# Scales of a quantised feed-forward network computed on GpSimd instead of VectorE, with a new instruction order

## What was changed

Three things. First, the scales of gate and up (columns 4 and 5), the lower bound of the product's scale (column 2) and the scale of the result (column 7) leave VectorE: `scale_sums` and `scale_result` compute them on GpSimd. Second, the first tile's result is no longer finished by one VectorE instruction: ScalarE scales it (`scale_down(0)`) and GpSimd adds the residual (`add_residual(0)`), as was done for the next three. Third, the lists of calls of all four compute engines have a new order.

```diff
         xm = sb("xm", [P, 2, C])
         xqT = sb("xqT", [P, 2, CC, P], BF16)
-        ffn = sb("ffn", [P, TILES - 1, C])
+        ffn = sb("ffn", [P, TILES, C])
         xq_cls = sb("xq_cls", [P, CC, 2 * QR - 1], BF16)
         g_diag = sb("g_diag", [P, P])
...
                                  vg[g, :, bs, :]).then_inc(vb_loaded[1 + half], 16)
             for k, t in enumerate(ORDER[:-1]):
-                sp.wait_ge(*((added, k) if k else (out_ready, 1)))
+                sp.wait_ge(added, k + 1)
                 if t == 0:
                     sp.dma_start(out[:, 0:1, :].rearrange("b s c -> s b c"),
...
             transpose_probs(3, (pT_ready, 2))
             gate_up(0)
-            transpose_probs(4, (pT_ready, 3))
-            transpose_xq(1, (sg_ready, 1))
             mix(3)
+            transpose_xq(1, (sg_ready, 1))
+            transpose_probs(4, (pT_ready, 3))
             gate_up(1)
-            mix(4)
-            transpose_xq(2, (sg_ready, 3))
             attend_out(3, (h1_ready, 3))
+            transpose_xq(2, (sg_ready, 3))
+            mix(4)
             gate_up(2)
+            transpose_g2(0, (pT_ready, 4))
             attend_out(4, (h1_ready, 4))
             spread_largest(2)
+            down(0, (oT_ready, 8))
             transpose_xq(3, (sg_ready, 5))
-            transpose_g2(0, (pT_ready, 4))
-            gate_up(3)
             transpose_g2(1, (g2T_ready, 2))
-            transpose_g2(2, (h1_ready, 5))
-            down(0, (oT_ready, 8))
+            gate_up(3)
             transpose_xq(4, (sg_ready, 7))
             gate_up(4)
             down(1, (oT_ready, 8))
+            transpose_g2(2, (h1_ready, 5))
             transpose_g2(3, (g2T_ready, 4))
             down(2, (h1_ready, 5))
-            down(3, (out_ready, 1))
+            down(3, (down_read, 1))
             transpose_last_g2(0)
             transpose_last_g2(1)
             transpose_last_g2(2)
             transpose_last_g2(3)
-            down(4, (down_read, 1))
+            down(4, (down_read, 2))
         @block.vector
...
                                              apply_absolute_value=True))
                 dve.wait_ge(rstd2_ready, k + 1)
-                r, least = rstd[0:n, t, 1, 2:3], rstd[0:n, t, 1, 3:4]
+                least = rstd[0:n, t, 1, 3:4]
                 link(nc.vector.tensor_scalar(z[:, 1:2], z[:, 0:1], 1.0 / QMAX, least, ALU.mult, ALU.max))
...
                                         ALU.mult, ALU.add).then_inc(xq_ready, 1)
-                nc.vector.scalar_tensor_tensor(out=z[:, 4:6], in0=z[:, 1:2].broadcast_to([n, 2]), scalar=r,
-                                               in1=wm[0:n, 0:2], op0=ALU.mult, op1=ALU.mult)\
-                    .then_inc(scale1_ready, 1)
-                nc.vector.scalar_tensor_tensor(out=z[:, 2:3], in0=z[:, 3:4], scalar=least,
-                                               in1=wscale[0:n, 1:2], op0=ALU.mult, op1=ALU.mult)\
-                    .then_inc(least2_ready, 1)
             def gate_product(k):
...
                 n = P
                 z = q1[0:n, t, :]
-                z5 = z[:, 5:6]
-                dve.wait_ge(scale1_ready, k + 1)
                 dve.wait_ge(least2_ready, k + 1)
                 dve.wait_ge(g2_ready, 2 * k + 2)
...
                 nc.vector.reciprocal(z[:, 3:4], z[:, 6:7]).then_inc(scale2_ready, 1)
-                nc.vector.scalar_tensor_tensor(out=z[:, 7:8], in0=z[:, 6:7], scalar=z5,
-                                               in1=wm[0:n, 2:3], op0=ALU.mult, op1=ALU.mult)\
-                    .then_inc(dequant_ready, 1)
             def last_product():
                 k, t, n = TILES, ORDER[TILES], P
                 z = q1[:, t, :]
-                z5 = z[:, 5:6]
                 dve.wait_ge(lifted, 6 + 2 * k - 2)
-                dve.wait_ge(scale1_ready, k + 1)
                 dve.wait_ge(least2_ready, k + 1)
                 m = z[:, 6:7]
...
                 nc.vector.reciprocal(z[:, 3:4], m).then_inc(scale2_ready, 1)
-                link(nc.vector.scalar_tensor_tensor(out=z[:, 7:8], in0=m, scalar=z5,
-                                                    in1=wm[0:n, 2:3], op0=ALU.mult, op1=ALU.mult))
             def lift_last(j):
...
                 t = ORDER[k]
                 n = rows(t)
-                if k < TILES:
-                    dve.wait_ge(dequant_ready, k + 1)
+                dve.wait_ge(dequant_ready, k + 1)
                 dve.wait_ge(d_psum, k + 1)
                 nc.vector.scalar_tensor_tensor(out=o_sb[0:n, t, :], in0=bank[DOWN_BANK[k]][0:n, 0:C],
...
             variance(1)
             add_pos(2)
-            spread(2)
             mean_shift(1)
+            spread(2)
             variance(2)
             add_pos(3)
+            mean_shift(2)
             spread(3)
             variance(3)
-            mean_shift(2)
-            add_pos(4)
-            mean_shift(3)
             copy_yT_lo(1)
+            add_pos(4)
             copy_yT_lo(2)
-            copy_yT_lo(3)
+            spread(4)
+            mean_shift(3)
+            variance(4)
+            rotate(0)
             dve.wait_ge(kc_psum, 1)
             nc.vector.tensor_copy(vT[:, :, :], bank[1][:, 0:2 * QR:QR].unsqueeze(2).broadcast_to([P, 2, P]))\
                 .then_inc(vT_ready, 1)
-            spread(4)
-            variance(4)
+            mean_shift(4)
             nc.vector.tensor_copy(kr[:, :, :, 0], bank[1][:, 2 * QR:P:QR].unsqueeze(2)
                                   .broadcast_to([P, 2, B // 2])).then_inc(kc_copied, 1)
-            rotate(0)
             rotate(1)
-            mean_shift(4)
             rotate(2)
+            copy_yT_lo(3)
+            copy_yT_lo(4)
             rotate(3)
             sum_wo(1)
-            copy_yT_lo(4)
             rotate(4)
             sum_wo(2)
...
             nc.vector.tensor_scalar(wm[:, :], bank[7][:, 0:3], 1.0 / (C * INNER), 1e-5,
                                     ALU.mult, ALU.max).then_inc(wm_ready, 1)
+            mask_scores(2)
             dve.wait_ge(wm_ready, 1)
             nc.vector.reciprocal(wscale[:, :], wm[:, :]).then_inc(wscale_ready, 1)
-            rotate(6)
             sum_exps(1)
-            mask_scores(2)
+            rotate(6)
             rotate(7)
             sum_exps(2)
             rotate(8)
-            rotate(9)
             clip(0, 0)
+            rotate(9)
             clip(0, 1)
             norm2(0)
...
             gate_product(0)
             norm2(2)
-            gate_product(1)
             product_scale(0)
+            gate_product(1)
+            clip(2, 0)
             product_scale(1)
             norm2(3)
             gate_product(2)
-            clip(2, 0)
             largest_of_class(2)
             clip(2, 1)
...
             norm2(4)
             gate_product(3)
-            finish(0)
             product_scale(3)
             last_product()
...
                 act.wait_ge(dequant_ready, k + 1)
                 act.wait_ge(d_psum, k + 1)
-                nc.scalar.activation(ffn[0:n, k - 1, :], bank[DOWN_BANK[k]][0:n, 0:C], ACT.Identity,
+                nc.scalar.activation(ffn[0:n, k, :], bank[DOWN_BANK[k]][0:n, 0:C], ACT.Identity,
                                      scale=q1[0:n, ORDER[k], 7:8]).then_inc(down_read, 1)
...
             act.wait_ge(abs_done, 3)
             lift_weights(0, 0)
-            round_weights(0, 0)
+            lift_weights(0, 1)
             exps(2)
             copy_pT(1)
-            lift_weights(0, 1)
+            round_weights(0, 0)
             copy_oT(1)
             copy_pT(2)
-            round_weights(0, 1)
             lift_weights(1, 0)
+            round_weights(0, 1)
             round_weights(1, 0)
             copy_oT(2)
...
             round_weights(1, 1)
             exps(3)
-            copy_xqT(0)
             exps(4)
+            copy_xqT(0)
             nc.scalar.activation(ahead[:, :], mask_sb[:, 0:1], ACT.Silu)
             copy_pT(3)
-            lift_weights(2, 0)
             silu(0)
-            copy_pT(4)
+            lift_weights(2, 0)
             copy_xqT(1)
             copy_oT(3)
+            copy_pT(4)
+            round_weights(2, 0)
             silu(1)
             lift_weights(2, 1)
-            copy_oT(4)
-            copy_xqT(2)
             lift_product(0)
-            round_weights(2, 0)
+            copy_xqT(2)
+            copy_oT(4)
+            round_weights(2, 1)
             silu(2)
+            copy_g2T(0)
             lift_product(1)
-            round_weights(2, 1)
+            scale_down(0)
             copy_xqT(3)
             lift_product(2)
-            copy_g2T(0)
             silu(3)
             copy_xqT(4)
...
             copy_g2T(2)
             copy_g2T(3)
-            scale_down(2)
             lift_last(1)
             lift_last(3)
+            scale_down(2)
             scale_down(3)
             copy_last_g2T(1)
             copy_last_g2T(3)
-            act.wait_ge(out_ready, 2)
+            act.wait_ge(out_ready, 1)
```

(126 more changed lines are left out.)

## The computation

```python
h = patches @ W.T + b + pos_emb                 # 32 images x 16 patches, 256 wide
h = concat([cls_tok, h], axis=1)                # 17 tokens an image
h = h + attention(layernorm(h))                 # 16 query heads, 4 key/value heads, causal
def act_quant(x):
    scale = 127.0 / clip(max(abs(x), axis=-1), 1e-5)
    return clip(round(x * scale), -128, 127) / scale
def weight_quant(w):
    scale = 1.0 / clip(mean(abs(w)), 1e-5)
    return clip(round(w * scale), -1, 1) / scale
bitlinear = lambda x, w: act_quant(x) @ weight_quant(w).T
x = layernorm(h)
h = h + bitlinear(silu(bitlinear(x, w_gate)) * bitlinear(x, w_up), w_down)   # 256 -> 1024 -> 256
```

## The kernel as it stood

| | |
|---|---|
| median of 3 runs | 89.49 us (88.98 to 89.77) |
| the profiled execution | 89.06 us, its span 87.2 us |
| granted TensorE clock, mean | 0.996 |
| busy, share of the span | TensorE 89%, VectorE 73%, ScalarE 71%, GpSimd 54% |
| chain that ended last, by engine | TensorE 25%, VectorE 24%, DMA 20%, issue 9%, DMA queue of SyncE 8%, GpSimd 7%, ScalarE 2% |

### Its profile

One profiled execution on the slowest core, in us unless ns is written; L12 is line 12 of the kernel. 1 busy time (PEld: TensorE's weight loads), 2 busy tenths in 40 slices (PEclk: granted clock), 3 DMA queues, 4 the chain that ended last, 5 costly groups with the idle time before them and its releaser, 6 DMA issues.

```text
span 87.2 us, 2271 instructions
## 1 busy us (share of the span) xinstructions
PE 78.0 (89%) x852; PEld 63.9 (73%) x852; DVE 63.4 (73%) x178; ACT 61.5 (71%) x101; POOL 47.0 (54%) x64
## 2 busy tenths in 40 slices
PE   5999999999997999999999999799999697948920
PEld 5988787799996988997889873749878444525700
DVE  1310079579979998795948988989998798999420
ACT  2302056887978929997988899989798185996900
POOL 7935978999997822299943364130157030044600
PEclk9999999999999999999999999999999999999998
DMA  2989999999623200560000000000000000010242
GB/s 34 339 315 399 417 421 429 421 421 421 275 95 136 77 11 13 128 117 9 0 0 8 0 0 0 4 8 0 8 0 0 0 0 4 5 55 0 69 63 71
DMA packets 5985, 10.40 MB, mean 119 GB/s; under 512 B 2868, under 2 KB 4182, under 8 KB 5462
## 3 DMA queue, kind: packets, MB, share of 16 engines
q1 hardware_dynamic: 5692, 10.05, 32.0%
q10 hardware_dynamic: 282, 0.20, 0.8%
HBM read 9.17 MB, written 1.08 MB: 118 GB/s over the span
## 4 chain that ended last, share of the span: by engine, by line
PE 25%; DVE 24%; DMA 20%; issue 9%; SPq 8%; POOL 7%; ACT 2%; DVEq 0%; POOLq 0%
DMA wo_sb<-in_wo 20%; PE bank L345 8%; POOL rstd L1198 4%; PE bank L410 4%; DVE q L783 4%; PE bank L503 3%; SPq L240 3%; DVE g L759 3%; PE bank L362 3%; DVE stats L718 2%; SPq L245 1%; POOL g2q L1261 1%; PE bank L392 1%; DVE h_sb L706 1%; PE bank L489 1%
## 5 line engine op out<-in xcount | busy, mean ns | idle before, releaser
L410 PE MATMUL bank<-wo_sb,oT 128*128 128x256 f32 x64 | 14.8, 383 | 0.2 <-ACT oT L1012 0.2
L410 PEld LDWEIGHTS bank<-wo_sb,oT 128*128 128x128 f32 x64 | 11.8, 190 | 2.1 <-issue 0.4
L1198 POOL TENSOR_TENSOR rstd<-rstd,mhalf 128x2 f32<-128x2 f32 (+2 forms) x10 | 6.5, 648 | 9.4 <-DVE rstd L720 7.2
L512 PE MATMUL bank<-xw_sb 128*128 128x256 f32 x48 | 11.2, 387 | 0.0
L512 PEld LDWEIGHTS bank<-xw_sb 128*128 128x128 f32 x48 | 9.1, 196 | 1.5 <-DMA xw_sb<-in_xw 0.4
L1261 POOL TENSOR_SCALAR g2q<-rc 128x512 bf16<-128x512 f32 x6 | 3.7, 622 | 10.4 <-ACT rc L1063 10.2
L658 DVE TENSOR_TENSOR rc<-bank,tab_sb 128x512 f32<-128x512 f32 x10 | 6.8, 682 | 1.3 <-POOL qr L1216 1.0
L1216 POOL TENSOR_TENSOR qr<-rc,rs 128x256 f32<-128x256 f32 x8 | 6.4, 804 | 1.3 <-DVE rs L658 1.0
L1216 POOL TENSOR_TENSOR qr<-rs,rc 128x256 f32<-128x256 f32 x8 | 7.0, 877 | 0.0
L979 ACT COPY kb<-kr 32x544 f32<-32x544 f32 x8 | 5.3, 666 | 2.2 <-DVE kr L672 2.1
L658 DVE TENSOR_TENSOR rs<-bank,tab_sb 128x512 f32<-128x512 f32 x10 | 6.8, 678 | 0.0
(11 more groups left out here) (154 smaller groups left out, 208.8 us busy)
## 6 DMA issues: line engine op xcount, KB each, us to landing
xw_sb<-in_xw SPq DMA_DIRECT2D x6, 384.0 KB, 5.6
wq_sb<-in_wq SPq DMA_DIRECT2D x2, 512.0 KB, 8.4
raw_gate<-in_w_gate SPq DMA_DIRECT2D x1, 1024.0 KB, 10.1
raw_up<-in_w_up SPq DMA_DIRECT2D x1, 1024.0 KB, 12.1
raw_down<-in_w_down SPq DMA_DIRECT2D x1, 1024.0 KB, 14.1
wo_sb<-in_wo SPq DMA_DIRECT2D x1, 1024.0 KB, 17.7
wvk_sb<-in_wvk SPq DMA_DIRECT2D x1, 512.0 KB, 7.5
v_scratch<-v_sb SPq DMA_DIRECT2D x4, 128.0 KB
```

The lines of the kernel that those rows point to most:

```text
L410: last = nc.tensor.matmul(bank[7][:, 0:C], oT[:, t % 2, k // R, k % R, :], wo_sb[:, k // R, k % R, :], start=k == 0, stop=k == 2 * R - 1)
L512: last = nc.tensor.matmul(bank[t - 1][:, 0:C], xw_sb[:, c, tcols(t)], xw_sb[:, c, TOK:TOK + C], start=c == 0, stop=c == FC - 1)
L1198: nc.gpsimd.tensor_tensor(rstd[0:n, t, i, 1 + i:2 + 2 * i], rstd[0:n, t, i, 0:1 + i], mhalf[0:n, 0:1 + i], ALU.pow).then_inc(done, 1)
```

## Timing with the edit

New time over old: 0.9904, so faster.

| | before | after |
|---|---|---|
| median, 14 runs each | 88.98 us (88.63 to 89.77) | 88.43 us (87.60 to 88.99) |
| ratio, with its 95% interval | | 0.9904 (0.9874 to 0.9934) |
| the profiled execution, its span | 89.06 us, 87.2 us | 88.84 us, 87.0 us |
| busy: TensorE, VectorE, ScalarE, GpSimd | 89, 73, 71, 54% | 90, 69, 71, 61% |

The ratio is taken over the executions in the fast state alone and is not the quotient of the two medians, which is 0.994. So the change is faster by 0.55 us by the medians and by 0.96%, some 0.85 us, by the ratio: inside the range given and well short of the 2 us of the likeliest case.

The account below looks back on a forecast made before the run. VectorE was taken to set the pace from 45 to about 80 us. About 2.4 us spared there, 0.3 us at the front and 0.2 us in the tail made some 2.9 us; two thirds expected: 87.5 us, range 86.2 to 89.2.

Parts of the forecast that it names:

- the range given: Whole kernel: forecast time between 86.2 and 89.2 us.
- the likeliest case: Whole kernel: 87.5 us, from two thirds of some 2.9 us arriving.
- the first tile's finish: First tile's result, taken off VectorE: spares at most 0.47 us.
- 2.4 us: VectorE: two scales 1.3 us, product's bound about 0.7, first tile's result at most 0.47; most on the path.
- the front: Fourth tile's transpose remainder no longer behind the first output-weight sum; TensorE nearly full there, so 0.3 us gained.
- the tail: End of the kernel: last lifts stand ahead of the class scaling, 0.2 us gained.
- a few microseconds in hand: TensorE, 45 to 60 us: marked busy 14.34 of 15 us, but matmul ends are modelled, so some slack assumed.
- the strongest way to the other side: GpSimd's small operations near 0.75 us, queued ahead of VectorE's awaited power: five 0.7 us waits, about 90.6 us; slower 0.10.
- The step that failed: Tail: putting the last lifts ahead of the class scaling was to gain 0.2 us.
- GpSimd's operations: Fifteen small ones added on GpSimd, idle two thirds of the stretch: 0.3 us or less each.
- The scale ahead of the SiLU: A tile's first two GpSimd operations delay the SiLU 0.3 to 0.6 us, mostly hidden behind the previous tile's maximum.

Follow-up runs that it names:

- one piece of TensorE's new order: Kernel before, scales moved to GpSimd, third tile's attention output ahead of the class tile's transpose and fourth tile's mixing: 90.70 us, ratio 1.0148.
- GpSimd's swap at the end: Changed kernel with GpSimd adding the second tile's residual before the last tile's result scale: 88.38 us, ratio 0.9896.

## Review

### Why the prediction was right, and where its sum was off

The prediction was that VectorE sets the pace in the second half, that moving the scales off it and giving away the first tile's finish spares it 2.4 us, that the front gives 0.3 us and the tail 0.2 us, and that two thirds of the 2.9 us arrive: 87.5 us, counted from the 89.49 us of the first three runs. Measured were medians of 88.43 us against 88.98, and a ratio of 0.9904. The direction held, and so did the mechanism on VectorE; the sum was too large. Of the 2.9 us the second half gave 1.40, the front nothing that can be seen, and the tail took 0.55 away. The forecast gave "faster" a chance of 0.73 and "within 1%" one of 0.17; 0.96% lies at the edge of the second.

**The main cause.** Work taken off VectorE, with the lists reordered to suit, shortened the second half by 1.40 us (from VectorE's addition of the second patch tile's attention output, at 52.06 us before, to its last instruction), and the new order at the end gave 0.55 us of it back; the difference, 0.85 us, is 0.96% of 88.98. These lengths repeat: in the changed kernel with the old order in the front alone, both came out within 0.01 us. The gain hangs on the move: the scales moved to GpSimd in the old order made the kernel faster by the same 0.96% (ratio 0.9904), and the new order without the move, with the first tile's finish still given away, made it slower (1.0083).

**VectorE sets the pace: right, but not everywhere.** Of the 2.4 us spared, 0.3 us lay in the first patch tile's normalisation, behind which VectorE waits for TensorE's attention output: from that tile's addition to the next took 7.09 us before and after, and VectorE, done earlier, waited 0.36 us. In the rest its busy time fell by 2.08 us (27.02 to 24.94) and the stretch by 1.40 us. So what VectorE was spared had the size forecast, and 0.68 us of it became waiting: the largest wait, for the last down projection ahead of VectorE's last instruction, grew from 0.89 to 1.10 us, that for the class tile's largest value from 0.41 to 0.53 us, and a wait of 0.26 us came up in the last product.

**TensorE's slack: put too high.** The prediction gave TensorE a few microseconds in hand, and made it a condition that the new order does not meet TensorE first. In the kernel before, TensorE was marked idle for 1.31 us of the 16.54 from 52.06 to 68.60; in the changed one for 0.13 us of the 15.89 from 52.81 to 68.70. There the chain that ended last now runs over TensorE, where before it ran mostly over VectorE: from the first patch tile's addition to VectorE's last instruction some 18 of 37 us of the chain lie on TensorE, against some 5 of 38 before. So VectorE no longer sets the pace in that part, and sparing it more would not by itself shorten it. The ends of matmuls are modelled and no run made TensorE's work shorter, so this is read from the chain and not tried.

**The move and the order: neither sums up alone.** That the new order itself would cost anything was not in the prediction; the strongest way to the other side was seen in slow GpSimd operations. In the second half, up to VectorE's last instruction, the move alone gave 0.52 us, the order alone cost 0.34 us, and both together gave 1.40 us. In the old order VectorE, freed, came to the third tile's addition and waited 0.34 us for TensorE's attention output, so of the tile before it only 0.05 us was won (11.69 to 11.64 us). The new order computes that output sooner, but also puts the clipping of half the down weights ahead of that addition on VectorE; without the move the same tile took 12.30 us. The clipping took 0.60 us there, start to start; that it is the cause was read from the trace and not tried alone.

**The tail: forecast 0.2 us of gain, measured 0.55 us of loss.** The step that failed looked only at the lifts that come first, not at what was pushed behind them. ScalarE scales the class tile's result after the last lifts, and GpSimd adds the second tile's residual after a scale that waits for VectorE. So the stores of these tiles go out later and meet the last tile's store: from the class tile's store to the last one were 1.41 us instead of 2.32, and from VectorE's last instruction to the end 4.39 us instead of 3.84. With both places put back in the old order, and nothing else, the end took 3.77 us and the kernel 0.983 of before (0.979 to 0.987), with the second half as long as in the changed kernel; with GpSimd's place alone put back, 4.17 us. That the stores hold each other up is read from how their spacing and the end go together in all eight traces (2.3 to 2.4 us from the class tile's store to the last one where the end took 3.7 to 3.8 us, 1.3 to 1.4 us where it took 4.2 to 4.4); no run moved a store alone. The lifts' early place bought next to nothing: from the first patch tile's addition to VectorE's last instruction it is 36.99 us with it and 37.05 without.

**The front: forecast 0.3 us, none seen.** The remainder of the fourth tile's transpose no longer waits behind the weight sum, as forecast. Yet with the old order in the whole front the ratio is 0.9909 (0.9869 to 0.9948), against 0.9904 (0.9874 to 0.9934) with the new one. These intervals are wide enough to hide 0.3 us, so it is not shown that the front gives nothing.

**GpSimd's operations: 0.3 us forecast, 0.34 us measured** as the median, with single ones up to 0.63 us. They did not hold up the power that VectorE waits for: that wait is 0.2 us per tile before and after. The scale ahead of the SiLU, which was to take a share, held ScalarE up once for longer than 0.4 us: the class tile's scale stood behind the power of the tile after it and ended at 66.44 us, and ScalarE, 0.46 us without work, began that SiLU at 66.52. So the forecast's other side, 90.6 us by operations queued ahead of the power, did not come by the size of the operations. By the order it did: with the move and one piece of TensorE's new order, but the other lists as before, VectorE waited 2.75 us for a power that stood behind a rounding, and the kernel took 1.0148 of before.

The Trainium skill, page "PSUM — Partial Sum Buffer", section "Engine vs sequencer instructions", says that the queues of ScalarE, VectorE and GpSimd are strictly first in, first out. The trace of that last run agrees: GpSimd's rounding began at 65.07 us after 5.84 us of waiting, and the power behind it, whose input VectorE had finished at 64.01, only at 66.67 us.

### What to carry to other kernels

Taking small operations off the engine that sets the pace pays, but only up to the next engine's own limit: read, for each tile, what the freed engine will then wait for, and expect the order of the other engines to have to follow, all lists together. A new order is worth little by itself and can cost; here a single piece of it, set into the old lists beside the move, turned a gain of 1% into a loss of 1.5%. Before moving work "behind" something at the end of a kernel, look at which output stores hang on it: stores that leave bunched up against the last one lengthen the end, and keeping them early was worth 0.6 us here.

### What the runs showed of the hardware

- The moment at which the granted clock first rises differs from run to run and shifts the whole start. The first embedding sum came at 11.27 us before and 12.38 us after, with nothing changed ahead of it, and at 11.39 us with the old front put back. The traces' first record of the granted clock at its upper level (2.4 GHz) begins at 4.50, 7.27 and 4.04 us; TensorE had been running matmuls since 1.03 us in all three. In the changed kernel the embedding's matmuls start 0.43 us apart ahead of that record, and in all three 0.21 to 0.22 us apart behind it, so that from 4 to 8 us 19 matmuls ran before and 13 after. The clock of 1.00 that the view by stretch shows from 4 us on has no record under it until then. Over all eight traces the record begins between 3.90 and 7.27 us; the four with the new front had it later (4.68 or more) than the four with the old one (4.61 or less), and whether that is chance was not tried.
- The granted clock fell in two traces not long after TensorE had been made to wait: in the run with one piece of the order TensorE stood idle for 1.40 us ahead of 64.34 us, the clock was 0.50 from 66 to 68 us (the lower level, 1.2 GHz), and the next attention output took 5.41 us; in the kernel before, at 1.00, it took 3.72 us. In the other, with GpSimd's swap at the end, a wait of 1.07 us ahead of 39.90 us stood before a fall at 42.22. A wait alone does not decide it: 1.30 us ahead of 78.20 us in the kernel before left the clock at 1.00 up to 86.42.
- The first scale operation on GpSimd took 0.63 us in the first tile and 0.34 us later. The Trainium skill, page "SBUF — State Buffer", section "SBUF: two separate sides", says that a GpSimd operation and a VectorE operation in a two-port mode (or, beside a GpSimd operation that reads SBUF, one with two inputs in SBUF) share one pair of ports, which the first to start holds for its whole instruction. The slow one lay beside VectorE instructions (51.17 to 51.70 us), which would fit if one of these was of that kind; no run here isolates it.
